# Interleaving the end of two half blocks: last layer, turn, statistics and result of the first inside the second's second layer

## The diff under test

Two places move. In the last loop step (`ahead` false) the turn of x1_hat stands behind the last block of the second layer instead of before it; ScalarE's and VectorE's order there stays. In the last part, half a's last layer stands behind two of half b's four second-layer blocks, and its turn behind the third; ScalarE's scaling and VectorE's statistics move with it, and a's normalizing and result stand before b's statistics.

```diff
--- before.py
+++ after.py
@@ -538,9 +538,9 @@
                         pe.wait_ge(xt_lo_set, i + 2)
                         project_gate(i + 1, [0])
                     second_hidden_layer(f, with_lo, WHOLE, range(KF - 1))
+                    second_hidden_layer(f, with_lo, WHOLE, [KF - 1])
                     if not ahead:
                         turn_x1_hat(i)
-                    second_hidden_layer(f, with_lo, WHOLE, [KF - 1])
                     if ahead:
                         project_qk(i + 1)
                     last_layer(f, range(KF - 1), with_lo)
@@ -576,11 +576,13 @@
                 first_hidden_layer(fa, with_lo, a, range(KF // 2, KF))
                 first_hidden_layer(fb, with_lo, b)
                 second_hidden_layer(fa, with_lo, a)
-                second_hidden_layer(fb, with_lo, b)
+                second_hidden_layer(fb, with_lo, b, range(KF // 2))
                 last_layer(fa, range(KF), with_lo, a)
+                second_hidden_layer(fb, with_lo, b, [KF // 2])
+                turn_z(fa, a[1], a[2] + B_Z)
+                second_hidden_layer(fb, with_lo, b, range(KF // 2 + 1, KF))
                 last_layer(fb, range(KF), with_lo, b)
-                for f, (s, tiles, b0) in HALVES:
-                    turn_z(f, tiles, b0 + B_Z)
+                turn_z(fb, b[1], b[2] + B_Z)
 
             for p in range(len(FFN_PIECES)):
                 pe.wait_ge(ffn_hi_in[p], 16)
@@ -735,10 +737,11 @@
             silu_w1(fb, b)
             for f, part in HALVES:
                 gelus(f, h1_ps, C_SH1, g1_hi, g1_hi_set, part)
-            for f, part in HALVES:
-                gelus(f, h2_ps, C_SH2, g2_hi, g2_hi_set, part)
-            for f, part in HALVES:
-                scale_z(f, part)
+            gelus(fa, h2_ps, C_SH2, g2_hi, g2_hi_set, a)
+            gelus(fb, h2_ps, C_SH2, g2_hi, g2_hi_set, b, range(KF // 2))
+            scale_z(fa, a)
+            gelus(fb, h2_ps, C_SH2, g2_hi, g2_hi_set, b, range(KF // 2, KF))
+            scale_z(fb, b)
 
 
         @block.vector
@@ -1022,20 +1025,27 @@
             for f, part in HALVES:
                 for m in range(KF):
                     low_gelu(f, m, g1_hi, g1_lo, g1_hi_set, g1_lo_set, part)
-            for f, part in HALVES:
-                for m in range(KF):
-                    low_gelu(f, m, g2_hi, g2_lo, g2_hi_set, g2_lo_set, part)
-            for f, (s, tiles, b0) in HALVES:
-                z_statistics(f, b0 + B_Z, tiles)
-            for f, (s, tiles, b0) in HALVES:
+            def finish(f, part):
+                s, tiles, b0 = part
                 z_normalize(f, b0 + B_Z, tiles)
 
                 dve.wait_ge(z_hat_set, f + 1)
                 dve.wait_ge(out_free, 16 * CHUNKS)
                 dve.wait_ge(x1_kept, CHUNKS)
-                a, b = tiles[0], tiles[-1] + 1
-                dve.tensor_tensor(y_out[:, a:b, :], z_hat[:, a:b, :], x1_res[:, a:b, :],
+                t, u = tiles[0], tiles[-1] + 1
+                dve.tensor_tensor(y_out[:, t:u, :], z_hat[:, t:u, :], x1_res[:, t:u, :],
                                   ALU.add).then_inc(out_ready, 1)
+
+            for m in range(KF):
+                low_gelu(fa, m, g2_hi, g2_lo, g2_hi_set, g2_lo_set, a)
+            for m in range(KF // 2 + 1):
+                low_gelu(fb, m, g2_hi, g2_lo, g2_hi_set, g2_lo_set, b)
+            z_statistics(fa, a[2] + B_Z, a[1])
+            for m in range(KF // 2 + 1, KF):
+                low_gelu(fb, m, g2_hi, g2_lo, g2_hi_set, g2_lo_set, b)
+            finish(fa, a)
+            z_statistics(fb, b[2] + B_Z, b[1])
+            finish(fb, b)
 
 
         @block.gpsimd
```

## What the kernel has to compute

```python
x = x + layernorm(attention(layernorm(x)))
# feed-forward, on x1 = the x above
u = layernorm(x1)                       # "x1_hat"
h = silu((u @ W1.T) * s1) * ((u @ W2.T) * s2)     # 512 wide
h = gelu((h @ H1.T) * sh1)              # first hidden layer, exact GELU
h = gelu((h @ H2.T) * sh2)              # second hidden layer
z = (h @ W3.T) * s3                     # last layer, back to 128
out = x1 + layernorm(z)
```

## The kernel as it stood

| what | value |
|---|---|
| time, median of 3 runs | 300.65 us |
| the profiled execution's own time | 300.79 us |
| its span in the profile | 299.0 us |
| TensorE busy (matmul) | 281.3 us, 94% |
| VectorE, ScalarE, GpSimd busy | 232.5, 177.7, 121.0 us |
| chain of work that ended last: TensorE, ScalarE, VectorE | 75%, 10%, 6% |
| distance of two products of 256 columns in the last part | 0.12 us |
| distance of two products of 512 columns | 0.23 us |

### Its profile

How to read it: one execution, slowest core, us unless ns; L and a number is a source line. 1 busy time by engine, 2 the same in 40 slices (tenths; PEclk the granted TensorE clock), 3 DMA queues, 4 the chain that set the end, 5 groups by cost and what they waited for, 6 DMA issues and landing times.

```text
span 299.0 us, 4923 instructions
## 1 busy us (share of the span) xinstructions
PE 281.3 (94%) x1529; PEld 236.1 (79%) x1529; DVE 232.5 (78%) x671; ACT 177.7 (59%) x291; POOL 121.0 (40%) x164
## 2 busy tenths in 40 slices
PE   6599899999999999999999999999999999999990
PEld 2488677888888888888888888888888888778990
DVE  3576899868898689968888689968888678758754
ACT  2289444594565834595556734595556744686980
POOL 4561362325813463225723364235723334213702
PEclk9899999999999999999999999999999999999997
DMA  5994100010201020010201020010200020000011
GB/s 144 398 292 164 35 0 3 1 35 1 70 0 35 0 72 0 0 35 0 70 0 35 0 68 2 0 35 0 70 0 0 0 69 1 0 2 0 5 33 41
DMA packets 14988, 12.84 MB, mean 43 GB/s; under 512 B 992, under 2 KB 13280, under 8 KB 14976
## 3 DMA queue, kind: packets, MB, share of 16 engines
q1 hardware_dynamic: 13600, 9.45, 10.0%
q0 software_dynamic: 992, 2.90, 2.9%
q10 hardware_dynamic: 384, 0.33, 0.5%
HBM read 10.57 MB, written 2.10 MB: 42 GB/s over the span
## 4 chain that ended last, share of the span: by engine, by line
PE 75%; ACT 10%; DVE 6%; DMA 2%; POOL 2%; issue 2%; SPq 0%; DVEq 0%; POOLq 0%
PE bank L406 24%; PE bank L407 23%; PE bank L379 8%; PE bank L389 4%; PE bank L361 3%; ACT L599 3%; DMA att<-in_att_w 2%; PE bank L352 2%; PE bank L365 2%; ACT gelu_t L655 2%; PE bank L469 1%; ACT z_t L663 1%; ACT qk_t L599 1%; ACT h_hi L657 1%; PE bank L312 1%
## 5 line engine op out<-in xcount | busy, mean ns | idle before, releaser
L655 ACT ACTIVATE gelu_t<-bank,vec 128x512 f32<-128x512 f32 (+1 forms) x72 | 47.2, 655 | 52.1 <-PE bank L407 51.6
L406 PE MATMUL bank<-h_hi,ffn_hi 128*128 128x512 f32 (+1 forms) x180 | 66.3, 377 | 0.5 <-DVE h_lo L876 0.5
L407 PE MATMUL bank<-h_lo,ffn_hi 128*128 128x512 f32 (+1 forms) x180 | 64.9, 369 | 0.0
L407 PE MATMUL bank<-g_lo,ffn_hi 128*128 128x512 f32 (+1 forms) x144 | 51.9, 370 | 0.0
L406 PE MATMUL bank<-g_hi,ffn_hi 128*128 128x512 f32 (+1 forms) x144 | 51.9, 370 | 0.0
L647 ACT ACTIVATE silu_h<-bank,vec 128x512 f32<-128x512 f32 (+1 forms) x36 | 23.0, 642 | 29.0 <-PE bank L407 28.9
L406 PEld LDWEIGHTS bank<-h_hi,ffn_hi 128*128 128x128 f32 x180 | 33.9, 188 | 7.2 <-POOL h_hi L1091 0.9
L407 PEld LDWEIGHTS bank<-h_lo,ffn_hi 128*128 128x128 f32 x180 | 33.9, 188 | 4.9
L890 DVE TENSOR_TENSOR h_lo<-gelu_t,h_hi 128x512 fp32r<-128x512 f32 (+1 forms) x36 | 26.7, 759 | 12.9 <-ACT h_hi L657 12.7
L1091 POOL TENSOR_SCALAR h_hi<-silu_h 128x512 fp32r<-128x512 f32 (+1 forms) x36 | 26.1, 727 | 22.7 <-DVE silu_h L870 22.1
L406 PEld LDWEIGHTS bank<-g_hi,ffn_hi 128*128 128x128 f32 x144 | 27.1, 188 | 5.1 <-issue 0.3
(11 more groups left out here) (123 smaller groups left out, 548.8 us busy)
## 6 DMA issues: line engine op xcount, KB each, us to landing
ffn<-in_ffn_w SPq DMA_DIRECT2D x5, 512.0 KB, 8.7
ffn_hi<-in_ffn_w POOLq DMA_DIRECT2D x5, 512.0 KB, 5.6
x_res<-in_x SPq DMA_DIRECT2D x8, 256.0 KB, 2.9
x_in<-in_x SPq DMA_DIRECT2D x7, 256.0 KB, 2.8
out_x<-y_out SPq DMA_DIRECT2D x7, 256.0 KB, 2.2
att<-in_att_w SPq DMA_DIRECT2D x1, 320.0 KB, 7.4
ffn<-in_ffn_w SPq DMA_DIRECT2D x1, 256.0 KB, 9.2
ffn_hi<-in_ffn_w POOLq DMA_DIRECT2D x1, 256.0 KB, 7.2
```

Of the source, the lines that this page charges most:

```text
L406: pe.matmul(ps, ffn_hi[:, w], hi, start=start, stop=False)
L407: return pe.matmul(ps, ffn_hi[:, w], lo, start=False, stop=stop)
L655: act.activation(gelu_t[:, m, s], bank[b0 + m][:, s], ACT.Gelu, scale=col(scale + m))
```

## Timing with the edit

The kernel needs nearly the same time, 0.37% more.

The changed kernel takes 301.96 us (median of 9 runs, 301.55 to 302.96) against 300.94 us for the kernel before in the same comparison (9 runs, 299.87 to 301.42). The ratio is 1.0037, with a 95% interval of 1.0021 to 1.0054: 1.0 us slower, clear of noise, and under half a per cent.

The account below looks back on a forecast made before the run. Tail bound by TensorE until its last product, then one chain from scaling z to store. Lost cover and VectorE finishing the first half put the result 1.2 us later, so 300.65 becomes 301.8 us, range 300.7 to 302.8.

Parts of the forecast that it names:

- cover for the second half's activations: TensorE, last layer: first half's eight products (0.95 us) help fill 1.5 us; moved ahead, second half's block ends near 290.15.
- scaling at 292.4: Second half's last part: z scaling moves from 291.17 to about 292.4.
- statistics at 293.7: Second half's statistics on VectorE: could begin at 293.4, but VectorE is finishing the first half until about 293.7.
- end of the result at 297.0: Second half's end: 2.1 us to the normalizing and 1.2 us more; result ends near 297.0 instead of 295.79.
- A term that was not there: VectorE, second half's last two low parts: first half's statistics stand between them and delay the last by about 0.15 us.
- VectorE's work on the first half: Tail: second half's statistics could start at 293.4 but find VectorE finishing the first half until about 293.7.
- the first half waited for nothing: Tail before the change: first half already waits for nothing, so moving it forward helps only by its small cost to second half.
- TensorE's 0.37 us in front of this turn: Last loop step: wait for x1_hat is saved, but GELU, table load and SiLU still release TensorE; nothing is gained.

## Afterwards

### Why the prediction was right

The forecast was 301.8 us, 0.4% slower than 300.65 us, and it gave a chance of 0.61 to a time within half a per cent of before. 301.96 us was measured, against 300.94 us for the kernel before in the same comparison. So the loss is 1.0 us where 1.15 to 1.2 us were forecast; that the two totals are only 0.16 us apart is in part luck, since the kernel before measured 0.3 us more than the forecast started from.

**The main cause: the first half's last-layer products were cover for the second half's activations.** In the kernel before, TensorE does the first half's eight last-layer products (0.95 us) between the second half's last second-layer block and its last layer. Just then ScalarE and VectorE need 1.5 us to make that block's activations and low part, so the products fill most of a wait, and six of the second half's own products fill the rest. The eight products hold nothing up there: the second half's last products start 0.16 us behind the low part (290.51 and 290.67), as close as after the change, when TensorE had been idle (291.66 and 291.81). The change puts the eight products ahead of the block. The total work of TensorE is the same, but the block ends later by those products, and behind it TensorE is now idle for 0.69 us. With these eight products moved alone, and the order of every other engine as before, the kernel took 301.99 us against 300.80 us, and the second half's result came 0.95 us later in the trace. The change as a whole makes it 1.17 us later.

**The sum, term by term.** Counted in both traces from one product some 27 us ahead of the end, the first behind the SiLU of the last loop step, the second half's z scaling is 1.17 us later: 0.95 us from the products, as the run that moved only them shows, and about 0.2 us from the two transposes of the first half's z that also stand ahead of the block (no run moved them alone; in the trace they widen the distance between the block's products around them by that much). The second half's statistics are 0.3 us further behind, because VectorE does the first half's result first. The stretch from statistics to result is 0.3 us shorter (3.29 against 3.59 us), because GpSimd's root for the second half no longer waits for the first's. The forecast had these terms: scaling at 292.4 (292.32 measured), statistics at 293.7 (293.65), end of the result at 297.0 (296.94).

**A term that was not there.** The first half's statistics between the last two low parts of the second half were said to delay the last one by 0.15 us. They don't: the rounded part on ScalarE ends at 291.21, and VectorE starts the low part at 291.24, as close behind as before the change (290.05 and 290.08). Without this term the forecast of the second half's scaling is about 292.3 (292.32 measured). The total did not depend on it, since the second half's statistics were held by VectorE's work on the first half until 293.65 in any case. The forecast also said that the first half waited for nothing at the end of the kernel before. It did wait a little: its z was scaled by 290.63, and its turn stood behind the second half's last products until 290.97. The end did not hang on that either.

**What the forecast did not see is that in the trace two paths end nearly level.** It named VectorE's work on the first half as 0.3 us on top of the wait. That work is also a path of its own. In the changed kernel with its last two products reading the third block's activations, so that TensorE does not wait for the fourth, the second half's scaling came 0.93 us earlier in the trace, and the result not at all, because VectorE still waited for the first half's root and made its result first. With the second half's statistics put ahead of the first half's result as well, the result came 1.26 us earlier and the time was 300.81 us against 300.80 us for the kernel before. With the statistics put first alone it came 0.33 us earlier, and the time stayed at 301.90 us. So TensorE's wait of 0.69 us is what the moved products leave behind, but by the trace removing this wait alone does not bring the loss back. The time of that run, 301.20 us, says otherwise, and this stays open. The first half's statistics sit in VectorE's queue behind the second half's third low part, and the trace shows that late too (290.07 against 289.13), since the products now stand ahead of the block that it waits for. The Trainium skill, "PSUM — Partial Sum Buffer", section "Engine vs sequencer instructions", calls the queues of ScalarE, VectorE and GpSimd strict FIFO; the trace agrees: VectorE left the second half's turned z alone from near 293.3 and came to it behind the first half's result, at 293.65.

**Finishing the first half early is worth little.** Its result came 0.96 us earlier (start 293.30 against 294.26), but the end is set by the second half's result and its transfer. The first half's share in the engines' queues cost the second only 0.3 us before, by the stretch from statistics to result, and that is an estimate of all that could be won there.

**The other edit moved a wait.** It puts the turn of x1_hat in the last loop step behind the second layer's last block. The forecast said that TensorE's 0.37 us in front of this turn are lost again at ScalarE's SiLU, so that nothing is gained. With that edit alone the kernel took 301.12 us against 300.96 us, ratio 1.0002, interval 0.9988 to 1.0016. ScalarE's queue holds rounding, the last GELU pair, a table load of 1.28 us and the SiLU in this order, and the rounding now starts later. 0.09 us reached the first product behind the SiLU, and nothing of it shows at the end. The Trainium skill, "ScalarE: Activation LUTs", section "What ACT_TABLE_LOAD costs", gives 1283 ns for the load, which this trace shows (1.28 us), and 1380 ns more for a drain, 2.66 us in all. The drain does not show in the changed kernel's trace: the last GELU ends at 267.48, the load starts at 267.50, and the SiLU at 268.79.

**What stays open.** In the run without the wait for the fourth block the trace from the first product behind the SiLU to the result was as long as in the changed kernel, but the median time was 301.20 us and not 302.0; between this run and the one that also puts the second half's statistics first, the result moves by 1.26 us in the traces and the time by only 0.4 us. The last transfer took different times in different executions, and so did the 269 us ahead of that product; one profiled execution of each kernel does not show which part is the kernel's. That the finding of two nearly level paths holds for the times is therefore not shown. The main cause does not rest on it. No run kept the rest of the change and put only the eight products back behind the block.

### What to carry to other kernels

Before work is moved earlier, look at what it covers where it stands. Here eight independent products right behind a block whose activations take 1.5 us to come back cost nothing; ahead of the block they delayed it, and the end, by their whole length of 0.95 us. Of two pieces that end a kernel, only the later sets the end: give the early one's work to the later one's gaps, and keep its statistics and result from standing in an in-order queue ahead of the later one's. And when two paths end nearly level, taking one wait away may show little, as in these traces (0.00 and 0.33 us, and 1.26 us for both); take both away before a cause is ruled out.

### What the runs showed of the hardware that was not expected

The stretch from the first product behind the SiLU to the second half's result repeats much better than the time. It was 27.62, 27.62 and 27.61 us in executions of three kernels with the same chain at the end, and 26.45 and 26.59 us in two kernels that share another chain, while the times of one kernel spread over 1.4 us and more. A change of 0.3 us is seen in such a stretch of the trace, and not in these medians; one of 0.1 us is not safely seen in either.

The wait of SyncE for the last transfer, of the same 128 KB each time, is not constant. The waits of the changed kernel:

```profile
SPq L80 <- DMA out_x<-y_out: 2.1, 1, 2.1
```

It was 2.1 us here, 2.4 us before, 1.4 us in the run without the wait for the fourth block and 2.8 us in the run that also puts the second half's statistics first.
